# Attention products two by two, one exponential over two banks

**Profile.** The page is one execution under the profiler, slowest core; times in us unless marked ns, Lnnn a source line. Parts: engine busy times, 40 slices in busy tenths (PEclk is TensorE's granted clock), DMA queues, the critical chain, the costliest instruction groups (busy, mean ns, idle before and its releaser), DMA issues.

```text
span 288.6 us, 4460 instructions
## 1 busy us (share of the span) xinstructions
PE 277.2 (96%) x1348; PEld 204.9 (71%) x1348; DVE 187.3 (65%) x321; ACT 193.9 (67%) x313; POOL 118.2 (41%) x183
## 2 busy tenths in 40 slices
PE   8789899999979999999999999999999999999996
PEld 6455455655337777878888888888888888888885
DVE  3699998888738893665456456446545645648953
ACT  4799788877775555595765766666576576669910
POOL 2767688753162181372333323323233332322510
PEclk9999999999999999999999999999999999999999
DMA  5920000000021002665443433534544444490103
GB/s 167 232 91 3 1 1 2 0 0 2 0 74 40 0 23 81 214 197 190 137 145 130 161 134 121 181 117 138 162 129 145 128 163 135 160 339 23 55 2 145
DMA packets 16576, 30.08 MB, mean 104 GB/s; under 512 B 2384, under 2 KB 11472, under 8 KB 16432
## 3 DMA queue, kind: packets, MB, share of 16 engines
q1 hardware_dynamic: 16416, 29.69, 32.0%
q10 hardware_dynamic: 144, 0.20, 0.2%
HBM read 28.70 MB, written 1.18 MB: 104 GB/s over the span
## 4 chain that ended last, share of the span: by engine, by line
PE 71%; DVE 15%; ACT 5%; DMA 4%; issue 2%; SPq 1%; DVEq 0%; ACTq 0%
PE ps L517 26%; PE ps L485 24%; PE ps L385 5%; PE ps L374 4%; PE ps L354 4%; PE ps L526 3%; DVE shift L984 3%; DMA gate_bc<-gate_scratch 1%; ACT probs L654 1%; PE ps L340 1%; DMA w_raw<-w_in 1%; PE ps L535 1%; DVE act_lo L1234 1%; PE ps L363 1%; PE ps L394 1%
## 5 line engine op out<-in xcount | busy, mean ns | idle before, releaser
L1225 DVE TENSOR_TENSOR act<-probs,gate_bc 128x1024 f32<-128x1024 f32 x27 | 33.7, 1247 | 65.6 <-ACT probs L731 65.6
L1343 POOL TENSOR_TENSOR w_lo<-w_raw,w_hi 128x256 fp32r<-128x256 f32 x32 | 31.4, 980 | 59.2 <-ACT w_hi L709 59.2
L1349 POOL TENSOR_TENSOR w_lo<-w_raw,w_hi 128x256 fp32r<-128x256 f32 x34 | 29.9, 880 | 52.4 <-ACT w_hi L718 48.6
L485 PE MATMUL ps<-xT_hi,w_hi 128*128 128x512 f32 x128 | 50.9, 398 | 0.0
L485 PE MATMUL ps<-xT_lo,w_hi 128*128 128x512 f32 x128 | 50.6, 396 | 0.0
L485 PE MATMUL ps<-xT_hi,w_lo 128*128 128x512 f32 x128 | 50.6, 395 | 0.0
L1234 DVE TENSOR_TENSOR act_lo<-act,act_hi 128x1024 fp32r<-128x1024 f32 x28 | 48.3, 1725 | 0.0
L517 PE MATMUL ps<-act_hi,w_hi 128*128 128x512 f32 x120 | 47.2, 393 | 0.8 <-DVE act_lo L1234 0.7
L517 PE MATMUL ps<-act_lo,w_hi 128*128 128x512 f32 x120 | 47.0, 392 | 0.0
L984 DVE TENSOR_REDUCE shift<-ps 128x4 f32<-128x512 f32 x64 | 42.7, 682 | 6.5 <-PE ps L354 6.3
L517 PE MATMUL ps<-act_hi,w_lo 128*128 128x512 f32 x120 | 46.7, 389 | 0.0
(11 more groups left out here) (168 smaller groups left out, 408.2 us busy)
## 6 DMA issues: line engine op xcount, KB each, us to landing
gate_bc<-gate_scratch SPq DMA_DIRECT2D x28, 512.0 KB, 3.7
w_raw<-w_in SPq DMA_DIRECT2D x68, 128.0 KB, 2.1
v_all<-v_in SPq DMA_DIRECT2D x1, 1024.0 KB, 10.1
krep<-gate_scratch SPq DMA_DIRECT2D x2, 512.0 KB, 4.9
k_parts<-gate_scratch SPq DMA_DIRECT2D x2, 512.0 KB, 8.2
x_all<-x_in SPq DMA_DIRECT2D x1, 768.0 KB, 5.6
out<-x_all SPq DMA_DIRECT2D x3, 256.0 KB, 2.1
krep<-krep_in SPq DMA_DIRECT2D x4, 144.0 KB
```

What stands on the lines that cost most here:

```text
L485: last = pe.matmul(ps[:, bank, :], w[:, c, :], xt[:, c, toks], start=k == 0, stop=k == 3 * C - 1)
L1225: dve.tensor_tensor(act[p][:, :], hid[:, slot, :], gates, ALU.mult).then_inc(act_done, 1)
L1343: pool.tensor_tensor(lo[:, :, :], w1_raw[j % 2][:, :, :], hi[:, :, :].bitcast(F32), ALU.subtract) \
```

**Timings so far.**

| what | value |
|---|---|
| median of three runs | 291.31 us (289.85 to 291.53) |
| the profiled execution: time, span | 290.72 us, 288.6 us |
| granted TensorE clock | 1.00 |
| TensorE busy | 277.2 us (96%) |
| ScalarE busy | 193.9 us (67%) |
| VectorE busy | 187.3 us (65%) |
| GpSimd busy | 118.2 us (41%) |

**Reference program.**

```python
def _L0_xattn_ref(q, k, v):
    B, S, E = q.shape            # 8, 128, 256
    H, KV = 32, 8
    D = E // H                   # 8
    G = H // KV                  # 4
    qh = q.reshape(B, S, KV, G, D).transpose(0, 2, 3, 1, 4)
    kh = k.reshape(B, S, KV, D).transpose(0, 2, 1, 3)
    vh = v.reshape(B, S, KV, D).transpose(0, 2, 1, 3)
    scores = jnp.einsum('bkgsd,bktd->bkgst', qh, kh) / math.sqrt(D)
    weights = jax.nn.softmax(scores, axis=-1)
    out = jnp.einsum('bkgst,bktd->bkgsd', weights, vh)
    return out.transpose(0, 3, 1, 2, 4).reshape(B, S, E)
...
x = x + _L0_xattn_ref(_layernorm(x, axis=-1), ctx_512, ctx_512)
x = x + _L0_ffn_ref(_layernorm(x, axis=-1), ...)
```

**Change tried.** The second pass's products are issued two by two, at odd n. One exponential of 128x1024 reads banks 2 and 3 and stands for two of 128x512. The copy of the first half of the shift goes from VectorE to ScalarE. The copies of ScalarE are placed so that one stands between any two exponentials, and from batch `EVEN` on TensorE turns the next queries ahead of the pair at n = 5 (before: after the product at n = 5).

```diff
@@ -370,7 +370,7 @@
                 half, k = divmod(n, KV4)
                 if k == 0:
                     pe.wait_ge(t2_copied, KVH * b + half + 1)
-                wait_reuse(pe, probs_ready, KV * b + n - 1)
+                wait_reuse(pe, probs_ready, KV * b + n - n % 2)
                 pe.matmul(ps[:, 2 + n % 2, :], k_pad[p][0:KROWS, half, k, :],
                           qT[p][0:KROWS, half, :, :].rearrange("p g q -> p (g q)"), start=True, stop=True).then_inc(st_done, 1)
 
@@ -401,7 +401,10 @@
                     scores(b, p, n)
                     if not back:
                         keep_clock(1 if n < KV - 1 else 3)
-                    if back:
+                    if more and b >= EVEN and n == KV - 3:
+                        queries(b + 1, 1 - p, 0)
+                    if back and n % 2 == 1:
+                        shifted_scores(b - 1, 1 - p, n - 1)
                         shifted_scores(b - 1, 1 - p, n)
                     if n == 1 and b < EVEN:
                         queries(b, p, 1)
@@ -411,7 +414,7 @@
                         turn_shift(b - 1, 1)
                     if late and n == 3:
                         turn_values(b - 2)
-                    if more and n == (KV - 3 if b >= EVEN else KV - 2):
+                    if more and b < EVEN and n == KV - 2:
                         queries(b + 1, 1 - p, 0)
                     if n == KV - 2:
                         turn_shift(b, 0)
@@ -540,7 +543,9 @@
 
             last_b = B - 1
             for n in range(KV):
-                shifted_scores(last_b, 1, n)
+                if n % 2 == 1:
+                    shifted_scores(last_b, 1, n - 1)
+                    shifted_scores(last_b, 1, n)
                 if n == 1:
                     values(last_b - 1, 0, 1)
                 if n == 2:
@@ -639,19 +644,20 @@
                 eng.activation(qT[p][0:QROWS, f, :, :].rearrange("p g q -> p (g q)"), ps[0:QROWS, 4, :], ACT.Copy) \
                    .then_inc(t1_copied, 1)
 
-            def copy_shift(b, p):
-
-                eng.wait_ge(t2_done, KVH * b + 2)
-                eng.activation(qT[p][QROWS:KROWS, 1, :, :].rearrange("p g q -> p (g q)"), ps[0:SROWS, 6, :], ACT.Copy) \
+            def copy_shift(b, p, half):
+
+                wait_reuse(eng, st_done, KV * (b - 2) + KV4 * (half + 1))
+                eng.wait_ge(t2_done, KVH * b + half + 1)
+                eng.activation(qT[p][QROWS:KROWS, half, :, :].rearrange("p g q -> p (g q)"), ps[0:SROWS, 6, :], ACT.Copy) \
                    .then_inc(t2_copied, 1)
 
             def weights_of(b, ns):
 
-                for n in ns:
+                for n in ns[::2]:
                     if n % KV4 == 0:
                         wait_reuse(eng, pv_done, KVH * b - 1 + n // KV4)
-                    eng.wait_ge(st_done, KV * b + n + 1)
-                    eng.activation(probs[:, n, :], ps[:, 2 + n % 2, :], ACT.Exp, scale=SOFTMAX_SCALE).then_inc(probs_ready, 1)
+                    eng.wait_ge(st_done, KV * b + n + 2)
+                    eng.activation(probs[:, n:n + 2, :], ps[:, 2:4, :], ACT.Exp, scale=SOFTMAX_SCALE).then_inc(probs_ready, 2)
 
             def values_of(b):
 
@@ -680,23 +686,24 @@
                     direct_hi(b + 1, 1 - p, 0)
                 if late:
                     values_of(b - 2)
-                weights_of(b - 1, range(2, 3))
-                copy_shift(b - 1, 1 - p)
-                weights_of(b - 1, range(3, 4))
+                copy_shift(b - 1, 1 - p, 1)
+                weights_of(b - 1, range(2, 4))
                 if direct:
                     direct_hi(b + 1, 1 - p, 2)
                 if guess:
                     guess_of(3, 1, slice(0, B // 2))
+                if more and not early:
+                    copy_queries(b + 1, 1 - p, 0)
                 weights_of(b - 1, range(4, 6))
                 if middle is not None:
                     q_hi_of(middle)
-                if more:
+                if more and early:
                     copy_queries(b + 1, 1 - p, 0)
-                weights_of(b - 1, range(6, 7))
+                copy_shift(b, p, 0)
                 if rounded is not None:
                     w1_hi_of(0, rounded)
                     w2_hi_of(0, rounded)
-                weights_of(b - 1, range(7, KV))
+                weights_of(b - 1, range(6, KV))
                 if end is not None:
                     q_hi_of(end)
 
@@ -794,9 +801,7 @@
             guess_of(1, 0, slice(EARLY, 4))
             k_hi_of(2)
             copy_queries(1, 1, 0)
-            eng.wait_ge(t2_done, 1)
-            eng.activation(qT[0][QROWS:KROWS, 0, :, :].rearrange("p g q -> p (g q)"), ps[0:SROWS, 6, :], ACT.Copy) \
-               .then_inc(t2_copied, 1)
+            copy_shift(0, 0, 0)
             k_ones(1)
             k_hi_of(3)
             attention(0, 1, late=False, end=0, rounded=-2, direct=True, early=True)
@@ -829,9 +834,8 @@
 
             weights_of(B - 1, range(0, 2))
             values_of(B - 2)
-            weights_of(B - 1, range(2, 3))
-            copy_shift(B - 1, 1)
-            weights_of(B - 1, range(3, KV))
+            copy_shift(B - 1, 1, 1)
+            weights_of(B - 1, range(2, KV))
             xT_hi_of(0)
             xT_hi_of(1)
             values_of(B - 1)
@@ -984,13 +988,6 @@
                 dve.tensor_reduce(shift[:, n, :], ps[:, SCORE_BANKS[(KV * b + n) % len(SCORE_BANKS)], :].rearrange("p (k t) -> p k t", k=KV4),
                                   AX_X, ALU.max, negate=True).then_inc(s_reduced, 1)
 
-            def copy_shift(b, p):
-
-                wait_reuse(dve, st_done, KV * (b - 2) + KV4)
-                dve.wait_ge(t2_done, KVH * b + 1)
-                dve.tensor_copy(qT[p][QROWS:KROWS, 0, :, :].rearrange("p g q -> p (g q)"), ps[0:SROWS, 6, :]) \
-                   .then_inc(t2_copied, 1)
-
             def denominators(b):
 
                 dve.wait_ge(att_turned, b + 1)
@@ -1100,8 +1097,6 @@
                         denominators(b - 2)
                     if late and n == (3 if b == 2 else 4):
                         divide(b - 2)
-                    if n == 6 and b > 0:
-                        copy_shift(b, p)
                     if b == B - 1 and n == 7:
                         statistics(b - 2)
                     if between is not None:
```

**Effect.** Run time went up by 1.4%.

The changed kernel takes 295.44 us (median of four runs, 293.63 to 296.29) against 291.42 us before (289.85 to 291.7). The ratio is 1.0144, 95% interval 1.0111 to 1.0177: slower by 1.4%. The profiled execution of after has a span of 291.8 us, that of before 288.6 us, both with a granted clock of 1.00.

A forecast was written before the change was run, and what follows sets the result against it. The prediction took TensorE to bound the steady batches and VectorE the stretch from 28 to 36 us. Its terms, -1.0 (opening) - 0.2 (batches) + 0.5 (end) = -0.7 us, gave 290.6 us, within 287.8 to 293.2 us.

The forecast's parts named there:

- TensorE is the limit in the steady batches, and the exponential takes about 1.01 us: Batches two to six: TensorE busy 8.10 of 8.10 us sets the pace; nearest row for the double exponential's shape, 1011 ns.
- An exponential is hidden wherever TensorE has 1.2 us of other work; one stall of 0.3 us a batch remains, against pauses of similar sum before, so each batch gains 0.05 us: Ahead of pairs in steady batches: only the first pair stalls, about 0.3 us; 0.05 us gained a batch, 0.2 us in all.
- Four double exponentials save ScalarE 0.7 us a batch: ScalarE, each batch: four double exponentials replace eight single, saving about 0.7 us; the copy taken over gives nearly all back.
- The VectorE copies off the chain bring 1.0 us: Opening, 28 to 36 us: two VectorE shift copies, about 1.4 us, leave the path; 1.0 us counted as gained.
- The end costs 0.5 us: After the last scores: nothing fills gaps, the last batch's pair and exponential run in turn, 0.5 us lost.
- The way to the other side: Seven batches: late ScalarE copies stall every pair 0.15 us, 4 us more, 294.6 us; slower by over 1% given 0.15.

**Why the prediction was wrong.**

**The main cause.** The change made the kernel slower, 295.44 us against 291.42 us, because one exponential over both banks leaves TensorE no bank to write to while it runs. A pair of second-pass products, the exponential that reads the pair, and the next pair go in turn: in the changed kernel's steady batches it is 1.25 us from the end of a batch's last pair to the start of the next batch's first. With single exponentials put back into the changed kernel, each product waiting for its own bank only and all else kept, it took 290.0 us against 290.83 us for the kernel before in the same set of runs, and a batch fell from 8.71 to 7.95 us. The Trainium skill, PSUM — Partial Sum Buffer, section "PSUM bank collisions raise a hardware error", says that TensorE may not write a bank in the quadrants that another engine is reading; here semaphores keep the two apart, and no run shows what happens otherwise.

**TensorE is the limit in the steady batches, and the exponential takes about 1.01 us.** Both right: TensorE was busy for 8.10 of 8.10 us, and the double exponential measured 1022 ns.

**An exponential is hidden wherever TensorE has 1.2 us of other work; one stall of 0.3 us a batch remains, against pauses of similar sum before, so each batch gains 0.05 us.** This is the step that failed. A batch lost 0.59 us (8.12 to 8.71): the stalls of the changed kernel cost 0.94 us a batch where 0.3 us was counted. There are two errors in it.

- The stall ahead of a batch's first pair was too small. TensorE has 0.82 us of work for a turn of 1.25 us and pauses for 0.43 us, and a pair behind a pause takes 0.70 us where one in the flow takes 0.47 us. The place costs 0.66 us, not 0.3 us. The 0.23 us came at both pauses of a batch, of 0.43 and of 0.05 us. The Trainium skill, TensorE: Matmul & The Clock Gate, section "Single matmul latency", gives 166 ns above the streaming time at full clock for a single bf16 matmul; the trace shows 0.23 us for a pair of fp32 products here, and the trace decides.
- Ahead of the pair of n = 4 and 5, 1.2 us of work were counted as enough for a turn of 1.27 us (64.77 to 66.04 us). TensorE's other work ended at 65.99 us and the pair could start at 66.04 us. A miss of 0.05 us cost 0.28 us.

The other half of the step, the pauses of before, was about right. A stall of 0.3 us and a gain of 0.05 us mean 0.35 us of them; the two places cost 0.94 us and the batch lost 0.59 us, so 0.35 us went away. TensorE was never idle there before, but two of its eight second-pass products a batch took 0.37 and 0.39 us in the chain, where the others took 0.23 or 0.24 us, which makes some 0.29 us of the 0.35:

```profile
55.64 0.37 PE ps L374
...
56.24 0.39 PE ps L374
```

**Four double exponentials save ScalarE 0.7 us a batch.** Too much, though it carried no term. The sum of durations overstates it, since two single ones in a row overlap. ScalarE's busy time in exponentials fell from 36.7 to 32.7 us over eight batches, 0.50 us a batch. The timeline of before (start us, us, operation):

```profile
60.37 1.08 ACT L654 ACTIVATE probs<-ps 128x512 f32<-128x512 f32 x2
```

Two single exponentials take 1.08 us together, though each is 0.60 us long, and a double one 1.02 us. So a pair saves 0.06 us where they run back to back, 0.24 us a batch. The Trainium skill, ScalarE: Activation LUTs, section "What ACT_TABLE_LOAD costs", says that ACTIVATEs back to back overlap by about 93 ns; the trace shows an overlap too, of 2 x 0.60 - 1.08 = 0.12 us.

**The VectorE copies off the chain bring 1.0 us.** Measured against the kernel before, they brought nothing by the second values copy (ScalarE's copy of a batch's values sums, made once a batch; the second one closes the opening): it started at 37.35 us against 37.43 us. With the copy alone moved on the kernel before it started at 37.56 us. VectorE's busy time from 28 to 36 us fell from 7.83 to 7.59 us there, ScalarE's rose from 6.49 to 7.12 us, and the chain went over to ScalarE. A chain tells what ended last, and not what the next longest path is. In the changed kernel, though, the copy's place did matter: with it put back on VectorE the second values copy started at 38.69 us, 1.34 us later. So what the copy is worth in the opening depends on the rest of the order; each of these figures is from one execution.

**The end costs 0.5 us.** Right for the last stretch (0.49 us, 7.39 against 6.90), but the stretch before it, from the sixth to the seventh values copy, lost 1.03 us more (9.22 against 8.19), which the forecast didn't price apart. With single exponentials put back it took 8.62 us, so the double ones account for 0.60 us of it; where the other 0.43 us comes from wasn't tried.

**The way to the other side.** It said that late copies would stall every pair by 0.15 us, for 4 us more and 294.6 us. The size was near the measured 295.44 us by luck, as the mechanism was another. The copies weren't late: all of ScalarE's 11.5 us of idle time ahead of exponentials was spent until TensorE's products were done, and the time didn't move when the first shift copy went back to VectorE (295.26 us). What stalled TensorE was the turn itself, at two of the four pairs.

**What to carry to other kernels.**

Two instructions on two banks are a double buffer, and one instruction over both takes it away: before fusing, lay the fused duration and both hand-overs (here 0.08 + 1.03 + 0.14 us) beside the work that the producer has at each place in its order. Count a near tie as a pause, and give each pause its restart (0.23 us here) on top. What fusing saves on the consumer is read from the spacing of back-to-back instructions, not from their durations, and it helps only where the consumer is the limit; here ScalarE was busy for 6.51 of 8.10 us and wasn't.

**What had not been expected.**

Products issued by twos with single exponentials made faster batches than products one by one: 7.95 us, against 8.10 us with the products one by one and the same copies on ScalarE, and the eighth values copy started at 84.12 us against 85.07 us. The two kernels differ in the issue by twos and in the place of the query products and of ScalarE's copies; which of these gives the 0.15 us wasn't tried. Their times, 290.0 and 289.77 us, don't differ.
